# A two-layer attention kernel on eight cores: the first three k/q projections as plain fp32 matmuls, scores directly behind them, value jobs and context load later

## Chip, cores and metric

The kernel runs on the 8 cores of one Trainium2 chip. Each core takes two of the sixteen batch elements and the whole set of weights; the cores exchange nothing. The metric is the device time of the slowest core in microseconds (us). Before the change it is 262.13 us, the median of 3 runs (261.67 to 262.37). A difference under 0.3% can't be told from no change here.

## The reference, cut to what matters

Layer 0 is a self-attention (16 heads of 64, d_model 128, 256 positions, whose projection has one weight set for the first 128 positions and another for the rest, and adds a second input u, here the context). Layers 1 and 2 are cross-attentions to the context (16 heads of 128), and an MLP ends it. Everything is float32.

```
for i in range(2):                       # positions 0:128, then 128:256
    h = einsum('od,bdl->bol', Wqkv[i], z[:, :, s:e]) + einsum('od,bdl->bol', Winj[i], u[:, :, s:e])
q, k, v = split(concatenate(h))
prob = softmax(einsum('bndi,bndj->bnij', q + r_w_bias, k) * 0.125)
x = layernorm(Wo @ einsum('bnij,bndj->bndi', prob, v) + bo + z)
...
x = res + _cross_attention(h, xf_1, wq1, bq1, wk1, bk1, wv1, bv1, wo1, bo1, bias_k1, bias_v1)
```

## The kernel before

Matmuls are done in three passes: each fp32 operand is split into a high part (rounded to the reduced type fp32r) and the rest, a low part, and a product is the sum of high times low, low times high and high times high (`three_pass`, lines 144 to 148). Every weight arrives in pieces of 128 x 1024 (512 KB; the first four, `HALVES`, of 128 x 512) in one of four `raw` buffers. For each piece ScalarE writes the high part (`split` of the scalar block, L479), and VectorE the first 448 columns and GpSimd the other 576 of the low part (L692 and L417). TensorE waits for both parts (`wait_split`), and the SP queue loads the next piece into a `raw` buffer when the split of the piece four places ahead of it is done.

The order of everything is written out by hand in tables at the top. `AHEAD` lists the projection jobs ahead of the first attention step, `SELF_STEPS` those that TensorE does in each of the 16 steps of layer 0 (a step is one pair of heads for one batch element), and `SPLIT_AHEAD` and `SPLIT_SELF` say when each piece is split. A job is named by kind: ("k0", p) and ("q0", p) are the keys and queries of head pair p, ("v0", half, c, b) the values of half the heads for positions 128c to 128c+127 and batch element b. The piece ("qk", p) feeds q0 p and k0 p.

In a step s of TensorE's program come the scores (`scores0`, L970), the first job of the step, the transposes of the step before (L985), the weighted values of two steps before (L1000), the other jobs, and for even steps an output product. On VectorE a step is: copy of transposed probabilities, av_lo in even steps, the two row maxima of the step's scores (L803), the low part of a q0 or k0 job of the step before (L702 or L706), the piece's split if `SPLIT_SELF` has one (L692), then reciprocals and the scaling of probabilities. On ScalarE it is: copy of the transposed probabilities, the high part of q0 or k0, the split, four exponentials (L571), and the copies of the value jobs out of PSUM (L498). A waiting instruction holds up all behind it on its engine.

The last word on who waits in a step is in these lines of TensorE's and VectorE's code:

```
for job in SELF_STEPS[s][:1]:
    project(job)                 # TensorE: directly behind scores0(s); waits for the job's split
...
dve.wait_ge(s0_done, 2 * s + x + 1)  # VectorE: maxima of step s wait for scores0(s); the split stands behind them
```

Of the kernel before, what the change touches and what calls it, by code (L numbers as in the profile page):

```python
# [27 lines left out]
P = 128  # L28
# [18 lines left out]
HALVES = [("k", 0), ("q", 0), ("k", 1), ("q", 1)]  # L47
SPLIT_AHEAD = HALVES[:3] + [("v0", 0, 0), ("v0", 0, 1)] + HALVES[3:]
SPLIT_SELF = {0: [("qk", 2)], 1: [("wo0",)], 2: [("qk", 3)], 3: [("v0", 1, 0)], 4: [("qk", 4)], 6: [("qk", 5)],
              7: [("v0", 1, 1)], 8: [("qk", 6)], 10: [("qk", 7)], 12: [("kv", 0, 0)], 13: [("kv", 0, 1)], 14: [("kv", 0, 2)],  # L50
# [15 lines left out]
STEPS = H + 4  # L66
PIECES = SPLIT_AHEAD + in_steps(SPLIT_SELF, UNITS) + SPLIT_BRIDGE + in_steps(SPLIT_CROSS[0], STEPS) + SPLIT_BETWEEN
PIECES += in_steps(SPLIT_CROSS[1], STEPS)
WHOLE = [piece for piece in PIECES if piece not in HALVES]
NUMBER = {piece: i for i, piece in enumerate(PIECES)}  # L70
HELD = ("wo0", "qo")
SHORT = [x for x in PIECES if x[0] not in HELD]
LONG = [x for x in PIECES if x[0] in HELD]
RAW_SLOTS, SHORT_SLOTS, LONG_SLOTS = 4, 5, 4
WARM_UPS, WARM_NORM, WARM_TRANSPOSED = 9, 9, 5
HI_ACT = 1024
# [11 lines left out]
FILL = [[(kind, ly, j) for j in range(H // 2) for kind in "KV"] for ly in range(LAYERS)]  # L88
AHEAD = [("k0", 0), ("q0", 0), ("k0", 1), ("v0", 0, 0, 0), ("v0", 0, 0, 1)]
SELF_STEPS = [[] for _ in range(UNITS)]  # L90
for _s in range(UNITS):
# [3 lines left out]
    if _b == 1 and _p + 2 < PAIRS:  # L95
        SELF_STEPS[_s].append(("k0", _p + 2))
for _s, _v in ((0, (0, 1, 0)), (1, (0, 1, 1)), (4, (1, 0, 0)), (6, (1, 0, 1)), (8, (1, 1, 0)), (9, (1, 1, 1))):
    SELF_STEPS[_s].insert(0, ("v0", *_v))
# [58 lines left out]
def build(nc, d, out):  # L157
    with ExitStack() as ctx:
# [36 lines left out]
        def from_spare(*shape):  # L195
# [103 lines left out]
        def bank_of(n):  # L299

            return (PJ + TB + [AVB])[n] if n < len(AHEAD) else PJ[n % 2]

# [43 lines left out]
        @block.sync  # L346
        def _(sp):
            loaded = 0

            def load(count):  # L350

                nonlocal loaded
                for i in range(loaded, min(loaded + count, len(PIECES))):
# [4 lines left out]
                    src = d["w_halves"][HALVES.index(PIECES[i])] if PIECES[i] in HALVES else d["w"][WHOLE.index(PIECES[i])]  # L358
                    sp.dma_start(raw[i % RAW_SLOTS][:, 0:columns(PIECES[i])], src).then_inc(raw_in[i % RAW_SLOTS], 16)
                    loaded = i + 1  # L360

            def load_out_bias(n):

                wait(sp, bias_added, n)
                if n == 0:

                    sp.wait_ge(zu_lo, 2)
                for b in range(B):
                    sp.dma_start(out_bias[:, b, :], d["out_biases"][n:n + 1].to_broadcast([P, L])).then_inc(out_bias_in, 16)

            sp.dma_start(X[:], d["x"].rearrange("b d l -> d b l")).then_inc(x_in, 16)
            load(1)
            sp.dma_start(u_raw[:], d["u"].rearrange("b d l -> d b l")).then_inc(u_in, 16)
            load(1)
            sp.dma_start(small[:], d["small"]).then_inc(small_in, 16)
            load(len(SPLIT_AHEAD) - 2)
            load(1)
            for i, rows in enumerate((shift_rows, shift_off)):
                sp.dma_start(rows, d["value_biases"][i]).then_inc(shift_rows_in, 16)
            sp.dma_start(c_raw[:], d["ctxT"]).then_inc(ctx_in, 16)  # L380
            load(2)
            for s in range(UNITS):
                load(len(SPLIT_SELF.get(s, [])))
                if s == SHIFT_STEP:

                    sp.wait_ge(shift_ready, 1)
                    sp.dma_start(shift_dram, shift_diff).then_inc(shift_stored, 16)
                if s == SHIFT_STEP + 2:
                    sp.wait_ge(shift_stored, 16)
                    load_shift(sp, 0, 0)  # L390
                    load_out_bias(0)
            load(len(SPLIT_BRIDGE) + sum(len(x) for x in SPLIT_CROSS[0].values()))
            load_out_bias(1)
            load(len(PIECES))
            load_out_bias(2)
            for b in range(B):
                sp.wait_ge(y_ready, b + 1)
                sp.dma_start(out[b], X[:, b, :]).then_inc(stored, 16)
            sp.wait_ge(stored, 16 * B)

        @block.gpsimd
        def _(pool):
# [31 lines left out]
            for s in range(UNITS):  # L434
# [28 lines left out]
        def _(act):  # L463
# [79 lines left out]
            act.activation(z_hi[:], X[:], ACT.Copy).then_inc(zu_hi, 1)  # L543
            split(SPLIT_AHEAD[0])
            act.wait_ge(u_in, 16)
            act.activation(u_hi[:], u_raw[:], ACT.Copy).then_inc(zu_hi, 1)
            split(SPLIT_AHEAD[1])
            act.wait_ge(small_in, 16)
            for i, job in enumerate(AHEAD):
                if i + 2 < len(SPLIT_AHEAD):  # L550
                    split(SPLIT_AHEAD[i + 2])
                evac(job)

            for s in range(UNITS):
# [19 lines left out]
                for job in SELF_STEPS[s]:  # L574
                    if job[0] not in ("q0", "k0"):
                        evac(job)
                if s == CONTEXT_STEP:
                    act.wait_ge(ctx_in, 16)
# [100 lines left out]
        def _(dve):  # L679
# [104 lines left out]
            dve.tensor_tensor(z_lo[:], X[:], z_hi[:].bitcast(F32), ALU.subtract).then_inc(zu_lo, 1)  # L784
            split(SPLIT_AHEAD[0])
            dve.wait_ge(zu_hi, 2)
            dve.tensor_tensor(u_lo[:], u_raw[:], u_hi[:].bitcast(F32), ALU.subtract).then_inc(zu_lo, 1)
            split(SPLIT_AHEAD[1])
            dve.wait_ge(small_in, 16)
            for i, job in enumerate(AHEAD):  # L790
                if i + 2 < len(SPLIT_AHEAD):
                    split(SPLIT_AHEAD[i + 2])
                evac(job)

            for s in range(UNITS):
# [116 lines left out]
        @block.tensor  # L912
        def _(pe):
            def project(job):
                n, (kind, *at) = JOB[job], job
# [4 lines left out]
                if kind in ("k0", "q0"):  # L920

                    first = 512 if kind == "q0" and piece_of(job) not in HALVES else 0
                    for c in range(2):
                        pos = slice(P * c, P * c + P)
                        for src, (m_hi, m_lo) in enumerate(((z_hi, z_lo), (u_hi, u_lo))):
                            if n == 0 and c == 0:

                                pe.wait_ge(zu_lo, src + 1)
                            cut = slice(first + 256 * c + P * src, first + 256 * c + P * src + P)
                            ins = three_pass(pe, bank[:, 256 * c:256 * c + 256], hi[:, cut], lo[:, cut], m_hi[:, :, pos],  # L930
                                             m_lo[:, :, pos], src == 0, src == 1)
# [43 lines left out]
            def transposes0(u):  # L975
                for x in range(2):
                    pe.wait_ge((normA_done, normB_done)[x], u + 1)
                    wait(pe, (ptA_ready, ptB_ready)[x], u)
                    if u == 0:

                        pe.wait_ge(k0_lo_ready, 2)
                        pe.wait_ge(v0_ready, 1)
                    for jt in range(2):
# [84 lines left out]
            for job in AHEAD:  # L1068
                project(job)
            pe.wait_ge(small_in, 16)  # L1070
# [189 lines left out]
```

## Time and profile before

| What | us |
|---|---|
| median of 3 runs | 262.13 |
| the profiled execution's own time | 261.61 |
| its span on the slowest core (core 0; the eight: 257.8 to 259.8) | 259.8 |
| TensorE busy (95%) | 247.3 |
| VectorE busy (73%) | 189.4 |
| ScalarE busy (73%) | 189.0 |
| GpSimd busy (37%) | 96.6 |

The span runs from the first to the last instruction of a core; the execution's own time lies 1.8 us above it. Busy shares are means over stages: layer 0 takes about the first 104 us, the bridge with the layer norms ends at about 127 us, and the cross-attentions and the MLP fill the rest. In the profile PE is TensorE's matmuls, DVE VectorE, ACT ScalarE, POOL GpSimd and SP the queue that issues most DMAs.

### The profile page before, as it was taken

The numbers are of one execution on the slowest core, as the hardware profiler recorded it, in microseconds if no ns is written. First come the engines' busy times: TensorE is split into PE (matmuls) and PEld (weight loads), VectorE is DVE, ScalarE is ACT, GpSimd is POOL, SyncE is SP. The second block draws the span as 40 slices with busy tenths as digits, with TensorE's granted clock in tenths as the row PEclk, the third lists the DMA queues.
The fourth block names the chain that finished last, engine by engine and source line by source line (L and its number), as shares of the span: only waits on it lengthen the run. The fifth ranks groups of instructions, "written<-read, shape, count | busy, mean of one in ns | idle before, by whom it ended". The sixth has DMA issues, their size and how long they took to land.

```text
span 259.8 us, 5740 instructions; the slowest of 8 cores (257.8 to 259.8 us)
## 1 busy us (share of the span) xinstructions
PE 247.3 (95%) x1966; PEld 221.8 (85%) x1966; DVE 189.4 (73%) x449; ACT 189.0 (73%) x493; POOL 96.6 (37%) x82
## 2 busy tenths in 40 slices
PE   6699999999999999999999999999699999999895
PEld 6678878787787787889899999999699999998795
DVE  2469896967678896559577888986937899985631
ACT  4579985877669877557977878766568899865480
POOL 2265552444134561524542232622625264600100
PEclk9799999999999999999999999999979999999999
DMA  6997436534020342435673622644724366200001
GB/s 142 274 226 230 136 118 162 45 111 132 0 82 3 122 124 81 126 120 163 160 245 85 161 85 83 186 139 110 174 81 161 86 201 209 38 0 0 3 1 40
DMA packets 10076, 30.18 MB, mean 116 GB/s; under 512 B 1120, under 2 KB 2880, under 8 KB 10048
## 3 DMA queue, kind: packets, MB, share of 16 engines
q1 hardware_dynamic: 9616, 28.25, 38.4%
q10 hardware_dynamic: 432, 1.57, 2.5%
q8 instruction: 16, 0.26, 0.4%
q14 instruction: 12, 0.10, 0.2%
HBM read 29.54 MB, written 0.28 MB: 115 GB/s over the span
## 4 chain that ended last, share of the span: by engine, by line
PE 68%; DVE 11%; ACT 9%; issue 7%; DMA 2%; POOL 1%; SPq 0%; ACTq 0%; DVEq 0%
PE bank L146 16%; PE bank L148 13%; PE bank L147 13%; PE bank L1000 6%; PE bank L970 6%; PE bank L985 5%; PE bank L1126 3%; ACT v_sb L630 3%; PE bank L1045 2%; DMA u_raw<-in_u 2%; PE bank L1036 2%; ACT av_hi L624 2%; DVE av_lo L767 2%; DVE v_sb L779 1%; ACT long_hi L479 1%
## 5 line engine op out<-in xcount | busy, mean ns | idle before, releaser
L417 POOL TENSOR_TENSOR short_lo<-raw,short_hi 128x576 fp32r<-128x576 f32 (+1 forms) x34 | 48.8, 1438 | 57.2 <-ACT short_hi L479 57.2
L417 POOL TENSOR_TENSOR long_lo<-raw,long_hi 128x576 fp32r<-128x576 f32 x17 | 25.2, 1483 | 39.7 <-ACT long_hi L479 39.4
L479 ACT ACTIVATE short_hi<-raw 128x1024 fp32r<-128x1024 f32 (+1 forms) x34 | 34.3, 1011 | 1.5 <-DMA raw<-in_w_halves 1.5
L630 ACT ACTIVATE v_sb<-bank,c_nmax 128x129 f32<-128x129 f32 x64 | 23.0, 366 | 14.1 <-DVE c_nmax L876 13.8
L692 DVE TENSOR_TENSOR short_lo<-raw,short_hi 128x448 fp32r<-128x448 f32 (+1 forms) x34 | 27.5, 810 | 3.3 <-ACT short_hi L479 3.3
L443 POOL TENSOR_TENSOR pB<-pB,rsumB 128x512 f32<-128x512 f32 x16 | 17.0, 1062 | 34.7 <-DVE pA L816 34.7
L146 PE MATMUL bank<-q0h,long_hi 128*128 128x256 f32 x64 | 20.8, 325 | 2.5 <-DVE v_sb L717 2.3
L779 DVE TENSOR_SCALAR v_sb<-v_sb,c_rsum 128x128 f32<-128x128 f32 x64 | 21.4, 376 | 1.1
L571 ACT ACTIVATE pA<-bank,nmaxA 128x256 f32<-128x256 f32 x32 | 14.9, 471 | 9.4 <-DVE nmaxA L803 9.2
L803 DVE TENSOR_REDUCE nmaxA<-bank 128x2 f32<-128x512 f32 x16 | 11.0, 689 | 13.7 <-PE bank L970 13.6
L506 ACT ACTIVATE k_sb<-bank,small 128x256 f32<-128x256 f32 x32 | 13.5, 474 | 9.9 <-PE bank L148 9.8
L1126 PE MATMUL bank<-k_sb,v_sb 128*128 128x129 f32 x128 | 20.2, 281 | 0.2
L1045 PE MATMUL bank<-v_sb 128*128 128x128 f32 x128 | 19.5, 274 | 0.0
L146 PE MATMUL bank<-c_lo,short_hi 128*128 128x256 f32 x64 | 19.1, 299 | 0.0
L146 PE MATMUL bank<-short_lo,c_hi 128*128 128x256 f32 x64 | 18.9, 295 | 0.0
L146 PE MATMUL bank<-long_lo,av_hi 128*128 128x256 f32 x64 | 18.5, 288 | 0.2 <-DVE av_lo L767 0.2
L624 ACT ACTIVATE av_hi<-bank,small 128x256 fp32r<-128x256 f32 x32 | 15.3, 478 | 4.3 <-PE bank L1045 4.3
L148 PE MATMUL bank<-short_hi,c_hi 128*128 128x256 f32 x64 | 18.4, 287 | 0.0
L147 PE MATMUL bank<-short_hi,c_lo 128*128 128x256 f32 x64 | 18.3, 286 | 0.0
L767 DVE SCALAR_TENSOR_TENSOR av_lo<-bank,small,av_hi 128x256 fp32r<-128x256 f32 x32 | 15.3, 479 | 4.0 <-ACT av_hi L624 3.6
L147 PE MATMUL bank<-q0h,long_lo 128*128 128x256 f32 x64 | 18.1, 283 | 0.0
L148 PE MATMUL bank<-q0h,long_hi 128*128 128x256 f32 x64 | 18.0, 282 | 0.0
(162 smaller groups left out, 874.1 us busy)
## 6 DMA issues: line engine op xcount, KB each, us to landing
raw<-in_w SPq DMA_DIRECT2D x47, 512.0 KB, 4.1
raw<-in_w_halves SPq DMA_DIRECT2D x4, 256.0 KB, 5.4
v_sb<-shift_dram ACTq DMA_DIRECT2D x2, 512.0 KB, 5.9
u_raw<-in_out_biases SPq DMA_DIRECT2D x6, 128.0 KB, 8.3
shift<-shift_dram SPq DMA_DIRECT2D x1, 512.0 KB, 6.1
shift<-shift_dram ACTq DMA_DIRECT2D x1, 512.0 KB, 6.6
X<-in_x SPq DMA_DIRECT2D x1, 256.0 KB, 3.0
u_raw<-in_u SPq DMA_DIRECT2D x1, 256.0 KB, 5.8
```

The source lines that it names most:

```text
L146: pe.matmul(out, w_hi, m_lo, start=start, stop=False, skip_group_check=skip)
L147: pe.matmul(out, w_lo, m_hi, start=False, stop=False, skip_group_check=skip)
L148: return pe.matmul(out, w_hi, m_hi, start=False, stop=stop, skip_group_check=skip)
L417: pool.tensor_tensor(lo[:, cut], raw_of(piece)[:, cut], hi[:, cut].bitcast(F32), ALU.subtract).then_inc(split_lo_pool, 1)
L479: act.activation(hi[:, cut], raw_of(piece)[:, cut], ACT.Copy).then_inc(split_hi_act, 1)
L624: act.activation(half_of(av_hi, u), weighted(u), ACT.Identity, bias=param(ly, BIAS_V, h - 4, 1)).then_inc(av_hi_ready, 1)
L630: ins = act.activation(cp[u % 3][:, b, :], SB[u % 2][:, 256 * b:256 * b + P + 1], ACT.Exp, bias=c_nmax[:, u % 3, b:b + 1], accum_out=c_sum ...
L692: dve.tensor_tensor(lo[:, cut], raw_of(piece)[:, cut], hi[:, cut].bitcast(F32), ALU.subtract).then_inc(split_lo_dve, 1)
L767: dve.scalar_tensor_tensor(half_of(av_lo, u), weighted(u), param(ly, BIAS_V, h - 4, 1), half_of(av_hi, u).bitcast(F32), ALU.add, ALU.subtr ...
L779: ins = dve.tensor_scalar(row, row, c_rsum[:, i, b:b + 1], None, ALU.mult)
L1045: ins = pe.matmul(weighted(u)[:, P * b:P * b + P], v_sb[:, b, P * (h - 3):P * (h - 3) + P], cpT[u % 2][:, b, :], start=True, stop=True)
L1126: ins = pe.matmul(SB[u % 2][:, 256 * b:256 * b + P + 1], q_sb[u % 2][:, b, :], k_sb[:, h - 1, b, :], start=True, stop=True)
```

## The change

The first three jobs (k0 0, q0 0, k0 1) no longer use split weights: their halves go by DMA into free columns of `v_sb`, and TensorE multiplies them as plain fp32 with the raw X and u. The value jobs of the first half, two of which stood in `AHEAD`, go into steps 0 and 1, so the scores of step 0 follow directly. The pieces leave the split ring (`RING` is `PIECES` without them), so the four `raw` buffers take other pieces at the start. Of the later pieces, the split of ("wo0",) goes from step 1 to step 4 and that of ("qk", 4) from step 4 to step 5; ("qk", 2) goes from step 0 to step 1. Warm-up matmuls are 7 instead of 9, and 5 new ones stand behind the X half of the first job. The SP queue loads the context behind step 6's transfers, in place of ahead of step 0.

```
-SPLIT_AHEAD = HALVES[:3] + [("v0", 0, 0), ("v0", 0, 1)] + HALVES[3:]
-SPLIT_SELF = {0: [("qk", 2)], 1: [("wo0",)], 2: [("qk", 3)], 3: [("v0", 1, 0)], 4: [("qk", 4)], 6: [("qk", 5)],
+DIRECT = HALVES[:3]
+SPLIT_AHEAD = [("v0", 0, 0)]
+SPLIT_LATE = {0: [("v0", 0, 1)]}
+SPLIT_SELF = {0: [("q", 1)], 1: [("qk", 2)], 2: [("qk", 3)], 3: [("v0", 1, 0)], 4: [("wo0",)], 5: [("qk", 4)], 6: [("qk", 5)],
...
-WARM_UPS, WARM_NORM, WARM_TRANSPOSED = 9, 9, 5
+WARM_UPS, WARM_LOAD, WARM_NORM, WARM_TRANSPOSED = 7, 5, 9, 5
...
-AHEAD = [("k0", 0), ("q0", 0), ("k0", 1), ("v0", 0, 0, 0), ("v0", 0, 0, 1)]
+AHEAD = [("k0", 0), ("q0", 0), ("k0", 1)]
...
-for _s, _v in ((0, (0, 1, 0)), (1, (0, 1, 1)), (4, (1, 0, 0)), (6, (1, 0, 1)), (8, (1, 1, 0)), (9, (1, 1, 1))):
+for _s, _v in ((0, (0, 0, 1)), (0, (0, 0, 0)), (1, (0, 1, 1)), (1, (0, 1, 0)), (4, (1, 0, 0)), (6, (1, 0, 1)), (8, (1, 1, 0)), (9, (1, 1, 1))):
     SELF_STEPS[_s].insert(0, ("v0", *_v))
...
+        direct = [v_sb[:, 1, 512 * i:512 * i + 512] for i in range(len(DIRECT))]
...
             sp.dma_start(X[:], d["x"].rearrange("b d l -> d b l")).then_inc(x_in, 16)
-            load(1)
+            load_direct(0)
             sp.dma_start(u_raw[:], d["u"].rearrange("b d l -> d b l")).then_inc(u_in, 16)
-            load(1)
+            load_direct(1)
             sp.dma_start(small[:], d["small"]).then_inc(small_in, 16)
-            load(len(SPLIT_AHEAD) - 2)
-            load(1)
+            load_direct(2)
+            load(RAW_SLOTS)
...
-            sp.dma_start(c_raw[:], d["ctxT"]).then_inc(ctx_in, 16)
-            load(2)
...
                     load_out_bias(0)
+                    sp.dma_start(c_raw[:], d["ctxT"]).then_inc(ctx_in, 16)
...
             act.activation(u_hi[:], u_raw[:], ACT.Copy).then_inc(zu_hi, 1)
-            split(SPLIT_AHEAD[1])
+            evac(AHEAD[0])
             act.wait_ge(small_in, 16)
-            for i, job in enumerate(AHEAD):
-                if i + 2 < len(SPLIT_AHEAD):
-                    split(SPLIT_AHEAD[i + 2])
-                evac(job)
+            evac(AHEAD[1])
+            split(SPLIT_AHEAD[0])
+            evac(AHEAD[2])
...
+            def project_direct(job):
+
+                n, piece = JOB[job], piece_of(job)
+                bank, w = bank_of(n), direct[DIRECT.index(piece)]
+                pe.wait_ge(direct_in[DIRECT.index(piece)], 16)
+                for src, moving in enumerate((X, u_raw)):
+                    if n == 0:
+                        pe.wait_ge((x_in, u_in)[src], 16)
+                    for c in range(2):
+                        cut = slice(256 * c + P * src, 256 * c + P * src + P)
+                        ins = pe.matmul(bank[:, 256 * c:256 * c + 256], w[:, cut], moving[:, :, P * c:P * c + P],
+                                        start=src == 0 and c == 0, stop=src == 1, skip_group_check=True)
+                    if n == 0 and src == 0:
+
+                        keep_warm(WARM_LOAD)
+                ins.then_inc(proj_done, 1)
...
             for job in AHEAD:
-                project(job)
+                project_direct(job)
```

VectorE changes like ScalarE at the start, and all three splitting engines split ("v0", 0, 1) at the end of step 0.

**TensorE's order at the start, now.** L1051 are the warm-ups, L936 the direct jobs (the weights lie in `v_sb`), L998 the scores of step 0, L149 the first pass of the first value job.

```order
L1051 MATMUL bank<-mean_w,ones 128x128 x6
L936 MATMUL bank<-X,v_sb 128x256 [waits x_in,direct_in0]
...
L1051 MATMUL bank<-mean_w,ones 128x128 x5
L936 MATMUL bank<-u_raw,v_sb 128x256 [waits u_in]
...
L936 MATMUL bank<-X,v_sb 128x256 [waits direct_in1]
...
L936 MATMUL bank<-X,v_sb 128x256 [waits direct_in2]
...
L998 MATMUL bank<-k0l,q0h 128x256 [waits k0_lo_ready,q0_ready,small_in]
...
L149 MATMUL bank<-short_lo,z_hi 128x512 [waits q0_ready,zu_lo,split_lo_pool,split_lo_dve]
```

The direct jobs wait for DMAs alone; the first wait for a split now stands behind the scores of step 0, at a value job.

**VectorE in step 5, before** (from the copy of transposed probabilities to the scaling).

```order
L727 COPY pTA<-bank 128x512 [waits av0_done,t0_done]
L803 TENSOR_REDUCE nmaxA<-bank 128x2 [waits s0_done]
L803 TENSOR_REDUCE nmaxB<-bank 128x2 [waits s0_done]
L702 SCALAR_TENSOR_TENSOR q0l<-bank,small,q0h 128x512 [waits q0_hi_ready]
L812 RECIPROCAL rsumA<-sumsA 128x2 [waits exp0_done]
```

**VectorE in step 5, now.**

```order
L739 COPY pTA<-bank 128x512 [waits av0_done,t0_done]
L813 TENSOR_REDUCE nmaxA<-bank 128x2 [waits s0_done]
L813 TENSOR_REDUCE nmaxB<-bank 128x2 [waits s0_done]
L714 SCALAR_TENSOR_TENSOR q0l<-bank,small,q0h 128x512 [waits q0_hi_ready]
L704 TENSOR_TENSOR short_lo<-raw,short_hi 128x448 [waits split_hi_act]
L822 RECIPROCAL rsumA<-sumsA 128x2 [waits exp0_done]
```

The low part of ("qk", 4), L704, stands now in step 5 behind both maxima, which wait for the scores of step 5.

**TensorE in step 5, now** (L998 its scores, L149 the first pass of job k0 4, which reads ("qk", 4)).

```order
L151 MATMUL bank<-av_hi,long_hi 128x512
L998 MATMUL bank<-k0l,q0h 128x256 [waits exp0_done,k0_lo_ready,q0_ready]
...
L998 MATMUL bank<-k0h,q0h 128x256 x2
L149 MATMUL bank<-z_lo,short_hi 128x256 [waits k0_lo_ready,split_lo_pool,split_lo_dve]
L150 MATMUL bank<-z_hi,short_lo 128x256
```

This order is that of before: k0 4 follows the scores of step 5 directly. What moved is the split that it reads.

## Rows read from the trace of the kernel before

**Rows 1.** Busy by stretch, core 0: us, PE (x), PEld, DVE, ACT, POOL, clock, DMA, GB/s.
```profile
18.00:22.00 4.00, 4.00 (x32) 3.45 (x34) 3.12 (x7) 3.92 (x12) 1.43 (x1) 1.00 0.90 264
...
80.00:100.00 20.00, 20.00 (x173) 15.67 (x170) 17.73 (x40) 17.57 (x52) 10.42 (x9) 1.00 0.30 91
```

**Rows 2.** TensorE timeline, core 0, value jobs ahead and scores: start, us, instruction, [idle].
```profile
14.96 0.47 PE L146 MATMUL bank<-short_lo,z_hi 128*128 128x512 f32 x1 [0.55 <-POOL short_lo L417]
17.87 0.38 PE L970 MATMUL bank<-k0l,q0h 64*128 64x256 f32 x2
21.81 0.39 PE L970 MATMUL bank<-k0l,q0h 64*128 64x256 f32 x2
22.71 0.50 PE L146 MATMUL bank<-short_lo,z_hi 128*128 128x512 f32 x1
26.60 0.39 PE L970 MATMUL bank<-k0l,q0h 64*128 64x256 f32 x2
```

**Rows 3.** ScalarE timeline, core 0: what the first transfers release, [idle before, releaser].
```profile
4.30 0.61 ACT L479 ACTIVATE short_hi<-raw 128x512 fp32r<-128x512 f32 x1
7.52 0.63 ACT L546 ACTIVATE u_hi<-u_raw 128x512 fp32r<-128x512 f32 x1 [2.60 <-DMA u_raw<-in_u]
8.71 0.63 ACT L479 ACTIVATE short_hi<-raw 128x512 fp32r<-128x512 f32 x1 [0.56 <-DMA raw<-in_w_halves]
10.24 0.63 ACT L479 ACTIVATE short_hi<-raw 128x512 fp32r<-128x512 f32 x1 [0.91 <-DMA raw<-in_w_halves]
```

**Rows 4.** ScalarE timeline, core 1: it waits for the first whole piece.
```profile
11.68 1.06 ACT L479 ACTIVATE short_hi<-raw 128x1024 fp32r<-128x1024 f32 x1 [0.38 <-DMA raw<-in_w]
```

**Rows 5.** TensorE timeline, core 0: plain fp32 matmuls of 128 columns, early and late.
```profile
1.17 4.09 PE L1024 MATMUL bank<-mean_w,ones 128*128 128x128 f32 x18 [1.17 <-POOL ones L405]
133.62 0.61 PE L1045 MATMUL bank<-v_sb 128*128 128x128 f32 x4
134.06 0.38 PE L1036 MATMUL bank<-small,v_sb 128*128 128x128 f32 x2
```

**Rows 6.** GpSimd and ScalarE timelines, core 0: three splits, exponentials of step 0, next copy.
```profile
12.94 4.57 POOL L417 TENSOR_TENSOR short_lo<-raw,short_hi 128x576 fp32r<-128x576 f32 x3 [1.18 <-ACT short_hi L479]
...
19.60 0.47 ACT L571 ACTIVATE pA<-bank,nmaxA 128x256 f32<-128x256 f32 x1
...
21.42 0.61 ACT L498 ACTIVATE v_sb<-bank 128x512 f32<-128x512 f32 x1
```

**Rows 7.** Step 5, core 0: TensorE's scores and job k0 4, then VectorE.
```profile
42.16 0.39 PE L970 MATMUL bank<-k0l,q0h 64*128 64x256 f32 x2
43.07 0.39 PE L146 MATMUL bank<-z_lo,short_hi 128*128 128x256 f32 x1
...
43.17 0.69 DVE L803 TENSOR_REDUCE nmaxA<-bank 128x2 f32<-128x512 f32 x1 [2.26 <-PE bank L970]
45.03 0.15 DVE L812 RECIPROCAL rsumA<-sumsA 128x2 f32<-128x2 f32 x1
```

**Rows 8.** VectorE timeline, core 0: splits of 448 columns in steps 3 and 6.
```profile
33.90 0.62 DVE L692 TENSOR_TENSOR short_lo<-raw,short_hi 128x448 fp32r<-128x448 f32 x1
49.74 0.98 DVE L692 TENSOR_TENSOR short_lo<-raw,short_hi 128x448 fp32r<-128x448 f32 x1
```

**Rows 9.** TensorE behind its longest later wait, core 0: timeline, then a stretch (us, busy, clock).
```profile
188.23 0.36 PE L146 MATMUL bank<-q0h,long_hi 128*128 128x256 f32 x1 [1.98 <-DVE v_sb L717]
190.00:192.00 2.00, 2.00 (x12) 0.50 0.53 203
```

**Rows 10.** The same wait and stretch on core 2.
```profile
187.88 0.36 PE L146 MATMUL bank<-q0h,long_hi 128*128 128x256 f32 x1 [1.98 <-DVE v_sb L717]
190.00:192.00 2.00, 2.00 (x19) 1.00 0.61 229
```

**Rows 11.** Spans and mean granted clock of these two cores.
```profile
core 0: 259.8 us, clock 0.987
...
core 2: 258.2 us, clock 1.000
```

More of the change, by code:

```diff
@@ L66 @@
 STEPS = H + 4
-PIECES = SPLIT_AHEAD + in_steps(SPLIT_SELF, UNITS) + SPLIT_BRIDGE + in_steps(SPLIT_CROSS[0], STEPS) + SPLIT_BETWEEN
-PIECES += in_steps(SPLIT_CROSS[1], STEPS)
+RING = SPLIT_AHEAD + in_steps({s: SPLIT_SELF.get(s, []) + SPLIT_LATE.get(s, []) for s in range(UNITS)}, UNITS) + SPLIT_BRIDGE
+RING += in_steps(SPLIT_CROSS[0], STEPS) + SPLIT_BETWEEN + in_steps(SPLIT_CROSS[1], STEPS)
+PIECES = DIRECT + RING
 WHOLE = [piece for piece in PIECES if piece not in HALVES]
-NUMBER = {piece: i for i, piece in enumerate(PIECES)}
+NUMBER = {piece: i for i, piece in enumerate(RING)}
 HELD = ("wo0", "qo")
-SHORT = [x for x in PIECES if x[0] not in HELD]
-LONG = [x for x in PIECES if x[0] in HELD]
+SHORT = [x for x in RING if x[0] not in HELD]
+LONG = [x for x in RING if x[0] in HELD]
 RAW_SLOTS, SHORT_SLOTS, LONG_SLOTS = 4, 5, 4
-WARM_UPS, WARM_NORM, WARM_TRANSPOSED = 9, 9, 5
+WARM_UPS, WARM_LOAD, WARM_NORM, WARM_TRANSPOSED = 7, 5, 9, 5
 HI_ACT = 1024
@@ L225, in build @@
         shift_in = [sem(f"shift_in{i}") for i in range(2)]
+        direct_in = [sem(f"direct_in{i}") for i in range(len(DIRECT))]
         (x_in, u_in, small_in, ctx_in, out_bias_in, stored, const, split_hi_act, split_hi_dve, split_lo_dve, split_lo_pool,
@@ L299, in bank_of @@
         def bank_of(n):
-            return (PJ + TB + [AVB])[n] if n < len(AHEAD) else PJ[n % 2]
+            return (PJ + TB)[n] if n < len(AHEAD) else PJ[n % 2]
         def wait_emptied(eng, n):
@@ L352, in load @@
                 nonlocal loaded
-                for i in range(loaded, min(loaded + count, len(PIECES))):
+                for i in range(loaded, min(loaded + count, len(RING))):
                     if i >= RAW_SLOTS:
@@ L357, in load, with load_direct @@
                             sp.wait_ge(split_lo_pool, i - RAW_SLOTS + 1)
-                    src = d["w_halves"][HALVES.index(PIECES[i])] if PIECES[i] in HALVES else d["w"][WHOLE.index(PIECES[i])]
-                    sp.dma_start(raw[i % RAW_SLOTS][:, 0:columns(PIECES[i])], src).then_inc(raw_in[i % RAW_SLOTS], 16)
+                    src = d["w_halves"][HALVES.index(RING[i])] if RING[i] in HALVES else d["w"][WHOLE.index(RING[i])]
+                    sp.dma_start(raw[i % RAW_SLOTS][:, 0:columns(RING[i])], src).then_inc(raw_in[i % RAW_SLOTS], 16)
                     loaded = i + 1
+            def load_direct(i):
+                sp.dma_start(direct[i], d["w_halves"][i]).then_inc(direct_in[i], 16)
             def load_out_bias(n):
@@ L367, in load_out_bias @@
                     sp.wait_ge(zu_lo, 2)
+                    sp.wait_ge(proj_done, len(AHEAD))
                 for b in range(B):
@@ L391, in _ @@
                     load_out_bias(0)
+                    sp.dma_start(c_raw[:], d["ctxT"]).then_inc(ctx_in, 16)
             load(len(SPLIT_BRIDGE) + sum(len(x) for x in SPLIT_CROSS[0].values()))
             load_out_bias(1)
-            load(len(PIECES))
+            load(len(RING))
             load_out_bias(2)
@@ L443, in _ @@
                 pool.tensor_tensor(probs[1][b][:], probs[1][b][:], factor, ALU.mult).then_inc(normB_done, 1)
+                for piece in SPLIT_LATE.get(s, []):
+                    split(piece)
                 if s == SHIFT_STEP - 2:
@@ L543, in _ @@
             act.activation(z_hi[:], X[:], ACT.Copy).then_inc(zu_hi, 1)
-            split(SPLIT_AHEAD[0])
             act.wait_ge(u_in, 16)
             act.activation(u_hi[:], u_raw[:], ACT.Copy).then_inc(zu_hi, 1)
-            split(SPLIT_AHEAD[1])
+            evac(AHEAD[0])
             act.wait_ge(small_in, 16)
-            for i, job in enumerate(AHEAD):
-                if i + 2 < len(SPLIT_AHEAD):
-                    split(SPLIT_AHEAD[i + 2])
-                evac(job)
+            evac(AHEAD[1])
+            split(SPLIT_AHEAD[0])
+            evac(AHEAD[2])
             for s in range(UNITS):
@@ L576, in _ @@
                         evac(job)
+                for piece in SPLIT_LATE.get(s, []):
+                    split(piece)
                 if s == CONTEXT_STEP:
@@ L784, in _ @@
             dve.tensor_tensor(z_lo[:], X[:], z_hi[:].bitcast(F32), ALU.subtract).then_inc(zu_lo, 1)
-            split(SPLIT_AHEAD[0])
             dve.wait_ge(zu_hi, 2)
             dve.tensor_tensor(u_lo[:], u_raw[:], u_hi[:].bitcast(F32), ALU.subtract).then_inc(zu_lo, 1)
-            split(SPLIT_AHEAD[1])
+            evac(AHEAD[0])
             dve.wait_ge(small_in, 16)
[L790 to L793, printed above, removed]
+            evac(AHEAD[1])
+            split(SPLIT_AHEAD[0])
+            evac(AHEAD[2])
             for s in range(UNITS):
@@ L820, in _ @@
                         evac(job)
+                for piece in SPLIT_LATE.get(s, []):
+                    split(piece)
                 if s == CONTEXT_STEP:
@@ L925, in project @@
                         for src, (m_hi, m_lo) in enumerate(((z_hi, z_lo), (u_hi, u_lo))):
-                            if n == 0 and c == 0:
-                                pe.wait_ge(zu_lo, src + 1)
                             cut = slice(first + 256 * c + P * src, first + 256 * c + P * src + P)
@@ L933, in project @@
                     _, c, b = at
+                    if job == V0_ORDER[0]:
+                        pe.wait_ge(zu_lo, 2)
                     pos = slice(P * c, P * c + P)
@@ L981, in transposes0 @@
                         pe.wait_ge(k0_lo_ready, 2)
-                        pe.wait_ge(v0_ready, 1)
                     for jt in range(2):
```

## The prediction

> **What bounds the kernel now.** I read the table of busy time by stretches first. From 18 to 100 us, in all seven stretches I asked for (first and last in [rows 1]), TensorE is busy for the whole length, and the list of waits shows not one on it there. So in layer 0 TensorE is the bound: a microsecond that its queue starts earlier comes back at the end, and a new wait on it is paid in full. Next I read TensorE's timeline at the start [rows 2]: the scores of step 0 begin at 17.87 us, those of step 1 at 21.81 and those of step 2 at 26.60. From step 2 to step 15 the change leaves TensorE's jobs as they are. What it wins at the start is therefore what it takes off 26.60; what it loses is any wait that it puts behind that point.
>
> **The start, part by part** (core 0, the slowest, as in the profiled execution).
>
> *Arrivals.* X, three weight halves, u and the small table stay in the same order on SP's queue, and the first whole piece, ("v0", 0, 0), still follows them. I keep their times: X and the first half by 4.30, u 7.52, second half 8.71, third half 10.24 [rows 3], the first whole piece 11.68, taken from core 1, which waits for it [rows 4]. The pieces behind it now need no free buffer, so they can only come sooner.
>
> *Direct jobs.* A plain fp32 call shows as two records. Four records of 128 columns take 0.44 us late in the kernel; the 18 records at the start take 4.09 us, 0.23 each, twice as long [rows 5]. A job has four calls of 256 columns: 1.76 us at the later rate, 3.6 at the early one. Seven warm-up calls (0.45 each) from 1.17 end at 4.35; the X half of the first job, the five extra warm-ups and the wait for u fill the time to 7.6. Then the u half (0.88) ends at 8.5, the second job runs from 8.8 to 10.55, the third to 12.3. Its evacuations run beside the third job, so the scores of step 0 start at 12.35, 5.5 us earlier than before.
>
> *Value jobs.* Two jobs that stood ahead now come behind these scores. They took 17.87 − 14.96 = 2.91 us, 1.46 each [rows 2], and they don't vanish. ("v0", 0, 0) lands at 11.7; ScalarE's high part takes 1.06 [rows 4], GpSimd's low part 4.57/3 = 1.52 [rows 6], so it is ready at 14.35. The scores take 22.71 − 21.81 = 0.90 [rows 2] and end at 13.25: a new wait of 1.1 us. The two value jobs end at 17.3. Job q0 1 needs the bank of the first value job; ScalarE empties it behind the exponentials. VectorE's first maximum stands behind its part of that piece (0.62 to 0.98 [rows 8], from 12.8) and the low part of k0 1 (about 0.62, a third of 45.03 − 43.17 [rows 7]), and starts at 14.2; so the exponentials run from 14.85 and take 21.42 − 19.60 = 1.82 [rows 6], and the copy ends at 17.3. It just fits. With the scores (0.90) and one value job (1.46) taken off 21.81 − 17.87 = 3.94, q0 1 costs 1.58 and ends at 18.9; the scores of step 1 end at 19.8. The next value job reads ("v0", 0, 1): ScalarE's split of it stands behind both copies, from 17.85 to 18.9, GpSimd's ends at 20.45. That is a second wait, of 0.7 us. From 22.71 to 26.60 there were a value job, the transposes and k0 2, 3.89 us; with the extra value job 5.35. So the scores of step 2 start at 20.5 + 5.35 = 25.9, **0.7 us earlier than before**. The bounds: without either wait and without the idle time, 12.35 + 0.90 + 2.91 + 1.58 + 0.90 + 5.35 = 24.0, a gain of 2.6; with the direct jobs largely at the early rate the third ends near 14.5 or 15, the same chain moves by 1.5, and the scores of step 2 come at 27.4, a loss of 0.8. I take 0.7, since it follows the landing of the first whole piece, and slower direct jobs would first eat into that 1.1 us wait.
>
> **Step 5.** Job k0 4 follows the scores of step 5 directly, at 43.07 [rows 7], and reads ("qk", 4). Its split stood in step 4; now it stands in step 5, on VectorE behind both maxima and q0l. The maxima wait for those very scores: the first starts at 43.17, and VectorE is through with q0l at 45.03, where the split now begins. Alone it takes 0.62, beside a GpSimd split 0.98 [rows 8]. With 0.05 of handover, k0 4 can start at 45.7 to 46.1 in place of 43.07: **a new wait of 2.65 to 3.0 us** on the bound engine, with all of TensorE's queue behind it. ScalarE makes its high part ahead of the step's exponentials, and so while VectorE is at the maxima; GpSimd's 1.52 [rows 6] follows that and would have to start after 44.1 to be the last. I expect it over before VectorE's begins, so I take 0.62 and 2.65. The Trainium skill (Perfetto Trace Analysis, Optimizing Scalar/DVE Operations) says that GpSimd and VectorE share a read port of SBUF, so that work moved between them may gain nothing; by that rule with both splits at once the wait would be 3.0 and the sum 0.35 more. The 0.98 row agrees, the 0.62 row shows the piece alone.
>
> *Clock.* The longest later wait, 1.98 us on core 0, is followed by matmuls at the granted clock 0.50, its lower level (1.2 GHz): 12 in two microseconds [rows 9]. On core 2 the same wait is followed by 19 at 1.00, 2.4 GHz [rows 10]. From the end of that wait core 0 takes 259.8 − 188.23 = 71.6 us, core 2 258.2 − 187.88 = 70.3 [rows 10, 11]: half clock cost 1.3 us. Two of the eight cores lost it. The wait of step 5 is longer, so I bound this term by 0 and 1.3; the slowest core already carries one such loss, and whether the slowest now carries two is about even: 0.65. The Trainium skill (Perfetto Trace Analysis, Matmul Optimizations) wants matmuls back to back in batches, since TensorE scales with its use; by it each core would lose, and the sum would have 1.3. Six cores disagree here.
>
> *Edits at no cost.* The split of ("wo0",) moves to step 4, where it replaces an equal one; its product is the last work of that step. The context load now stands on SP behind the step 6 transfers, and nothing needs it before step 11. SP's other loads still run three to four pieces ahead of the splits; were they late, each would cost its landing. The removed splits of three halves free ScalarE, VectorE and GpSimd, which were no bound; their time appears above only through the chain to ("v0", 0, 0).
>
> **Sum.** −0.7 + 2.65 + 0.65 = +2.6 us. Against the profiled execution's own 261.61 that is 264.2; its time lies 0.5 under the median of the runs, 262.13, and against that the prediction is **264.7 us**. The case's own range is 263.0 (gain 1.8 and no clock loss) to 266.5 (no gain, 3.0, and 1.3).
>
> **Rivals.**
> - *Even.* The two waits among the value jobs don't arise, because the pieces land sooner with four free buffers. The gain is 2.6, the step 5 wait takes 2.65 back, no clock is lost: 262.1. For it: core 0 is not the first to receive its data. Against: the first whole piece had a buffer before too. Chance 0.11.
> - *Faster.* The moved value jobs fall into time in which TensorE would wait, and the whole 5.5 us by which the scores come earlier is kept: 262.13 − 5.5 + 2.65 = 259.3. The place is steps 0 to 4; it decides from a gain of 3.5 us on, where 0.8 us (0.3%, about what a measurement can tell from no change) is left over step 5. Against: TensorE has no wait in these steps [rows 1] that two jobs of 1.46 could fill. Chance 0.05.
> - *Cold throughout.* The early matmuls stay at the early rate and the wait of step 5 costs the clock as well: +0.8 + 3.0 + 1.3 = +5.1, 267.2. For it: the first 18 records run at half the later rate [rows 5], and more waits come now in steps 0, 1 and 5. Against: five extra warm-ups cover the wait for u. Chance 0.12.
>
> The forecast itself has 0.72. Slower by over 0.3% (above 262.9) come the forecast and the cold case, 0.84; the even case gives 0.11 within 0.3%; faster has 0.05. The range from 262.0 to 266.8 takes in the even case and the forecast's bounds and leaves out the faster case and most of the cold one.
>
> **What would show it.** In the changed profile the scores of step 0 should start near 12.4 us on TensorE, with a wait for GpSimd's or VectorE's short_lo of about 1 us behind them; the scores of step 2 near 25.9. In step 5 the list of waits should name TensorE's first pass waiting for VectorE's short_lo, some 2.65 us long, as the longest between 18 and 100 us. If that wait is absent, or if the scores of step 2 start before 23 us, the prediction is wrong. If the wait is there and the time still falls, then TensorE was not the bound behind it.

## Result and the profile after

The changed kernel takes **267.19 us**, the median of 4 runs (266.87 to 267.89), against 262.25 for the kernel before beside it: ratio 1.0186, interval 1.0167 to 1.0205. The change costs 4.9 us; the prediction had 2.6, and its range ended at 266.8. Medians here and below leave out one run of e2 (287.2 us) and one of e6 (291.6), in which cores of one die ran at a lower granted clock. The profiled execution took 266.87 us, its span is 265.1 on core 7, the slowest.

The spans and granted clocks of three cores, and the page's line of the clock granted to TensorE in 40 slices of 6.6 us:

```profile
core 0: 262.5 us, clock 0.993
...
core 2: 264.6 us, clock 0.986
...
core 7: 265.1 us, clock 0.981
```
```profile
PEclk9999998599999999999999999999979999999999
```

The 8 and the 5 are the slices from 39.8 to 53 us, step 5 of layer 0. The 7 at 192 to 199 is the wait in the bridge between the cross-attentions, which the kernel before has too [rows 9].

The list of TensorE's waits on core 7 from 12 us on (us in total, times, longest):

```profile
PE bank L149 <- issue: 2.6, 3, 1.3
PE bank L149 <- DVE short_lo L704: 2.6, 1, 2.6
PE bank L149 <- DVE v_sb L729: 2.3, 2, 1.9
```

The second line is new and is the wait that the prediction named. The first is made of the two new waits at the start and a short one later; the third is the bridge.

**The start.** TensorE's timeline on core 7, the third direct job first, against [rows 2]:

```profile
10.77 1.03 PE L936 MATMUL bank<-X,v_sb 128*128 128x256 f32 x4
11.63 1.03 PE L936 MATMUL bank<-u_raw,v_sb 128*128 128x256 f32 x4
12.69 0.39 PE L998 MATMUL bank<-k0l,q0h 64*128 64x256 f32 x2
14.83 0.47 PE L149 MATMUL bank<-short_lo,z_hi 128*128 128x512 f32 x1 [1.16 <-issue]
19.19 0.39 PE L998 MATMUL bank<-k0l,q0h 64*128 64x256 f32 x2
21.43 0.47 PE L149 MATMUL bank<-short_lo,z_hi 128*128 128x512 f32 x1 [1.26 <-issue]
26.67 0.39 PE L998 MATMUL bank<-k0l,q0h 64*128 64x256 f32 x2
```

The scores of step 0 come 5.2 us earlier than on core 0 before, and those of step 2 at 26.67 in place of 26.60: all of it is gone again by step 2. On the mean of the eight cores the scores of step 2 come at 27.21, against 26.56 before. GpSimd's splits, core 7:

```profile
12.89 2.60 POOL L427 TENSOR_TENSOR short_lo<-raw,short_hi 128x576 fp32r<-128x576 f32 x2 [11.77 <-ACT short_hi L491]
...
19.49 3.23 POOL L427 TENSOR_TENSOR short_lo<-raw,short_hi 128x576 fp32r<-128x576 f32 x2 [0.96 <-ACT short_hi L491]
```

Each value job starts 1.94 us after the start of the GpSimd split that it reads (12.89 to 14.83, 19.49 to 21.43), while VectorE's parts were done at 13.46 and 20.06. Each of these GpSimd splits takes 1.84 us, so it ends 0.1 us ahead of the job. The profile names no releaser here ("issue"), but by these times GpSimd's part was the last. This was to be read before as well: GpSimd began at 12.94 [rows 6] and the first value job at 14.96 [rows 2], 2.02 us later. The mean of the record of three, 1.52, hid it, because the record merges two sizes. Its first split, of 576 columns, takes 1.87 us; with shapes kept apart, core 0 before, the other two are (mean ns behind the comma):

```profile
L417 POOL TENSOR_TENSOR short_lo<-raw,short_hi 128x576 fp32r<-128x576 f32 x1 | 1.8, 1822 | 0.0
L417 POOL TENSOR_TENSOR short_lo<-raw,short_hi 128x288 fp32r<-128x288 f32 x1 | 0.9, 949 | 0.0
```

**Step 5.** TensorE on core 7, then VectorE and GpSimd, against [rows 7]:

```profile
42.23 0.39 PE L998 MATMUL bank<-k0l,q0h 64*128 64x256 f32 x2
45.77 0.58 PE L149 MATMUL bank<-z_lo,short_hi 128*128 128x256 f32 x1 [2.56 <-DVE short_lo L704]
46.15 0.41 PE L150 MATMUL bank<-z_hi,short_lo 128*128 128x256 f32 x1
52.07 0.39 PE L998 MATMUL bank<-k0l,q0h 64*128 64x256 f32 x2
```
```profile
43.23 0.69 DVE L813 TENSOR_REDUCE nmaxA<-bank 128x2 f32<-128x512 f32 x1 [2.27 <-PE bank L998]
44.44 0.74 DVE L714 SCALAR_TENSOR_TENSOR q0l<-bank,small,q0h 128x512 fp32r<-128x512 f32 x1
45.10 0.62 DVE L704 TENSOR_TENSOR short_lo<-raw,short_hi 128x448 fp32r<-128x448 f32 x1
...
43.34 1.40 POOL L427 TENSOR_TENSOR short_lo<-raw,short_hi 128x576 fp32r<-128x576 f32 x1 [1.50 <-ACT short_hi L491]
```

The maxima start when the scores are there, the split follows q0l at 45.10, alone (GpSimd is through at 44.74), and k0 4 follows it at 45.77. From the scores to that job it is 45.77 − 42.23 = 3.54 us against 43.07 − 42.16 = 0.91 before: 2.63 more. But then the step does not go on at its old speed. The scores of step 6, core 0 before:

```profile
46.59 0.39 PE L970 MATMUL bank<-k0l,q0h 64*128 64x256 f32 x2
```

From the scores of step 5 to those of step 6 it took 46.59 − 42.16 = 4.43 us there; here it is 52.07 − 42.23 = 9.84. Of the 5.41 between them 2.63 is the wait and **2.78 the clock behind it**. Windows (us, length, TensorE busy, granted clock, DMA, GB/s) on core 7, then on core 0, which has the same wait of 2.56 us:

```profile
46.00:48.00 2.00, 2.00 (x10) 0.50 0.23 74
48.00:50.00 2.00, 2.00 (x12) 0.50 0.34 98
50.00:52.00 2.00, 2.00 (x10) 0.54 0.88 351
...
46.00:48.00 2.00, 2.00 (x17) 1.00 0.48 59
48.00:50.00 2.00, 2.00 (x22) 1.00 0.46 81
```

Core 7 stays at the lower level, 1.2 GHz, for some 6 us; core 0 keeps 2.4 GHz and takes 7.05 us. Over the eight cores the step takes 7.04 and 7.05 (no loss, two cores), 8.41 to 8.67 (1.4 to 1.6 lost, five cores) and 9.84. The sum of the span against core 0 before: +0.07 at the start, +2.63 wait, +2.78 clock, −0.18 from step 6 to the end: +5.3.

### The profile page after: what moved, and what is told of

The parts are those of the page before. It is cut to its first block, busy times and chain, and to the rows that moved or that the text cites. A ratio compares the mean times of both kernels' runs of the same rounds, so it can differ in the third digit from the quotient of the medians.

```text
span 265.1 us, 5713 instructions; the slowest of 8 cores (262.5 to 265.1 us)
## 1 busy us (share of the span) xinstructions
PE 250.1 (94%) x1960; PEld 223.2 (84%) x1960; DVE 186.5 (70%) x446; ACT 187.4 (71%) x490; POOL 93.7 (35%) x79
## 4 chain that ended last, share of the span: by engine, by line
PE 68%; DVE 12%; ACT 8%; issue 8%; DMA 3%; SPq 0%; ACTq 0%; DVEq 0%
PE bank L149 15%; PE bank L151 13%; PE bank L150 12%; PE bank L1027 6%; PE bank L1012 6%; PE bank L998 6%; PE bank L1153 3%; DMA v_sb<-in_w_halves 3%; ACT v_sb L642 2%; PE bank L1072 2%; PE bank L1063 2%; ACT av_hi L636 2%; DVE av_lo L779 2%; PE bank L936 1%; DVE v_sb L791 1%
## 5 line engine op out<-in xcount | busy, mean ns | idle before, releaser
L427 POOL TENSOR_TENSOR short_lo<-raw,short_hi 128x576 fp32r<-128x576 f32 (+1 forms) x31 | 45.9, 1485 | 66.9 <-ACT short_hi L491 66.8
L491 ACT ACTIVATE short_hi<-raw 128x1024 fp32r<-128x1024 f32 (+1 forms) x31 | 32.4, 1048 | 0.0
L704 DVE TENSOR_TENSOR short_lo<-raw,short_hi 128x448 fp32r<-128x448 f32 (+1 forms) x31 | 24.0, 774 | 3.4 <-ACT short_hi L491 3.4
L149 PE MATMUL bank<-q0h,long_hi 128*128 128x256 f32 x64 | 21.0, 328 | 2.5 <-DVE v_sb L729 2.3
L149 PE MATMUL bank<-c_lo,short_hi 128*128 128x256 f32 x64 | 19.1, 299 | 0.0
L149 PE MATMUL bank<-short_lo,c_hi 128*128 128x256 f32 x64 | 18.8, 294 | 0.0
L149 PE MATMUL bank<-long_lo,av_hi 128*128 128x256 f32 x64 | 18.4, 288 | 0.2 <-DVE av_lo L779 0.2
```

The lines of the kernel that those rows point to most:

```text
L149: pe.matmul(out, w_hi, m_lo, start=start, stop=False, skip_group_check=skip)
L427: pool.tensor_tensor(lo[:, cut], raw_of(piece)[:, cut], hi[:, cut].bitcast(F32), ALU.subtract).then_inc(split_lo_pool, 1)
L491: act.activation(hi[:, cut], raw_of(piece)[:, cut], ACT.Copy).then_inc(split_hi_act, 1)
L704: dve.tensor_tensor(lo[:, cut], raw_of(piece)[:, cut], hi[:, cut].bitcast(F32), ALU.subtract).then_inc(split_lo_dve, 1)
```

## Experiments

Two questions stood open, each with two theories. Does the place of the ("qk", 4) split make nearly all of the loss, or does the start? And is about half of the loss in step 5 the clock, which a filled wait would give back, or is all of it waiting? Fills are plain matmuls whose results nobody reads (e3, e5 to e9).

**e1_qk4_step4**: the change, with that split back in step 4.

```
-SPLIT_SELF = {0: [("q", 1)], 1: [("qk", 2)], 2: [("qk", 3)], 3: [("v0", 1, 0)], 4: [("wo0",)], 5: [("qk", 4)], 6: [("qk", 5)],
+SPLIT_SELF = {0: [("q", 1)], 1: [("qk", 2)], 2: [("qk", 3)], 3: [("v0", 1, 0)], 4: [("wo0",), ("qk", 4)], 6: [("qk", 5)],
```

> The changed kernel with the split of (qk, 4) back in step 4, behind that of (wo0). Theory A (the late split is the loss: 2.65 us of waiting in step 5 and 1.4 to 2.8 us of half clock behind it): the wait in step 5 is gone, no half clock follows, and the time falls by 4.0 to 5.4 us from 267.2, to between 261.8 and 263.2. Rival B (the start loses time as well: the scores of step 2 come at 26.0 to 28.5 us on the eight cores, against 25.9 to 27.5 before): the wait is gone but 1 us or more stays, 263.3 to 264.5. Rival C (a second split in step 4 makes ScalarE or VectorE the bound there): a new wait in step 4 or 5 of about 1 us.

Measured: 263.03 us (12 runs), ratio 1.0028 [1.0011, 1.0046]. No TensorE wait is left between 30 and 100 us, and the step takes its 4.43 us on every core. TensorE on core 0, the first value job and step 5, and a window at the start (us, length, then PE, PEld, DVE, ACT, POOL busy, clock, DMA, GB/s):

```profile
14.97 0.47 PE L149 MATMUL bank<-short_lo,z_hi 128*128 128x512 f32 x1 [1.59 <-issue]
...
43.94 0.39 PE L998 MATMUL bank<-k0l,q0h 64*128 64x256 f32 x2
44.85 0.39 PE L149 MATMUL bank<-z_lo,short_hi 128*128 128x256 f32 x1
...
48.37 0.39 PE L998 MATMUL bank<-k0l,q0h 64*128 64x256 f32 x2
```
```profile
16.00:18.00 2.00, 2.00 (x6) 1.53 (x5) 0.74 (x4) 1.17 (x5) 0.37 (x1) 0.50 0.94 254
```

The place of one split is worth 267.19 − 263.03 = 4.2 us. Without it the change is still some 0.3% slower, at the edge of what can be told from no change; so the start shows no gain in this form. On cores 0 and 5 half clock follows the first wait at the start (1.59 us here, then the window at 0.50), and the scores of step 1 come 8.5 us behind those of step 0, against 6.5 to 7.0 on the others.

**e2_late_split_alone**: the kernel before, with only the later splits moved as in the change.

```
-SPLIT_SELF = {0: [("qk", 2)], 1: [("wo0",)], 2: [("qk", 3)], 3: [("v0", 1, 0)], 4: [("qk", 4)], 6: [("qk", 5)],
+SPLIT_SELF = {0: [("qk", 2)], 2: [("qk", 3)], 3: [("v0", 1, 0)], 4: [("wo0",)], 5: [("qk", 4)], 6: [("qk", 5)],
```

> The kernel before, with only two entries of the split table moved as in the change: (wo0) from step 1 to step 4 and (qk, 4) from step 4 to step 5. Theory A: a wait of 2.65 us for VectorE's short_lo in step 5 and half clock behind it on most cores: 262.25 + 2.65 + 1.4 to 2.8 = 266.3 to 267.7. Rival B (half of the loss comes from the new start): only 264.5 to 265.5.

Measured: 267.42 us (3 runs), ratio 1.0207 [1.0171, 1.0243]. The slowest core, 6, timeline and window:

```profile
42.26 0.39 PE L970 MATMUL bank<-k0l,q0h 64*128 64x256 f32 x2
45.80 0.58 PE L146 MATMUL bank<-z_lo,short_hi 128*128 128x256 f32 x1 [2.56 <-DVE short_lo L692]
52.13 0.39 PE L970 MATMUL bank<-k0l,q0h 64*128 64x256 f32 x2
```
```profile
46.00:48.00 2.00, 2.00 (x10) 0.50 0.63 160
```

The same wait and the same half clock make the step 9.87 us long on this core, without any change at the start. The loss needs nothing else. Half clock "on most cores" was expected; it followed on three of the eight (3, 5 and 6), and the other five took 7.05 or 7.06. One core is enough, since the slowest sets the time. The interval of e2 overlaps that of the whole change, so what the start adds to the full change can't be told from these two.

**e3_warm_step5**: the change, with TensorE's wait in step 5 filled. The step's scores are followed by a short wait for the transposed probabilities, so that the bank is free, and 11 plain matmuls.

```
+if s == 5:
+    pe.wait_ge(ptA_ready, 4)
+    for _ in range(11):
+        pe.matmul(TB[0][:, 0:P], ones[:], mean_w[:], start=True, stop=True)
```

> The changed kernel with 11 plain matmuls of 128 columns (0.22 us each, 2.4 us in all) on a free bank in TensorE's program of step 5, ahead of job k0 4. Theory A with the clock as its second half: the wait for short_lo shrinks to about 0.2 us, k0 4 still starts about 2.65 us late, but no half clock follows on any core, and the time falls by 1.4 to 2.8 us, to between 264.4 and 265.8. Rival (the half clock comes from something else in steps 5 and 6, such as the load of all eight cores): no change, 267.2.

Measured: 265.52 us, ratio 1.0125 [1.0093, 1.0156]. Core 2, timeline and windows:

```profile
43.97 0.39 PE L998 MATMUL bank<-k0l,q0h 64*128 64x256 f32 x2
44.88 2.72 PE L1104 MATMUL bank<-mean_w,ones 128*128 128x128 f32 x22
47.51 0.39 PE L149 MATMUL bank<-z_lo,short_hi 128*128 128x256 f32 x1
51.03 0.39 PE L998 MATMUL bank<-k0l,q0h 64*128 64x256 f32 x2
```
```profile
46.00:48.00 2.00, 2.00 (x19) 1.90 (x18) 1.86 (x7) 1.63 (x8) 0.48 (x1) 1.00 0.80 136
```

The job k0 4 comes as late as without the fill, 3.54 us behind the scores. But every core stays at 1.00 there, and the step takes 7.04 to 7.06 us on all eight. So the wait alone costs 265.52 − 263.03 = 2.5 us of the median and the clock behind it 267.19 − 265.52 = 1.7: the theory that all is waiting falls.

**e4_both_splits_early**: e1, and ScalarE splits ("v0", 0, 1) between the two value copies of step 0 in place of behind both.

```
+late = iter(SPLIT_LATE.get(s, []))
...
-for piece in SPLIT_LATE.get(s, []):
-    split(piece)
+        for piece in late:
+            split(piece)
```

> e1 and in addition ScalarE's split of (v0, 0, 1) between the two value copies of step 0 in place of behind both. Theory A plus the second start wait: TensorE's wait ahead of the first value job of step 1 (1.3 to 2.1 us in the changed kernel) falls by about 1.2 us, and the scores of step 2 start that much earlier than in e1: 1.2 us under e1, between 260.6 and 262.0. Rival (GpSimd, busy with the probabilities of step 0, is what ends the wait): no gain over e1.

Measured: 262.26 us (12 runs), ratio 1.0005 [0.9978, 1.0031]. The way from the scores of step 1 to those of step 2 falls from 7.5 us to 6.2 to 6.6, as the second wait goes or shrinks to 0.2 to 0.3 us. But half clock now follows the first wait on cores 3, 5 and 6, and takes it back there. So the time missed the 260.6 to 262.0 that was expected, and the intervals of e4 and e1 overlap. Core 3, ScalarE at the first whole piece, then TensorE and a window:

```profile
12.71 1.06 ACT L491 ACTIVATE short_hi<-raw 128x1024 fp32r<-128x1024 f32 x1 [1.42 <-DMA raw<-in_w]
...
15.78 0.77 PE L149 MATMUL bank<-short_lo,z_hi 128*128 128x512 f32 x1 [2.54 <-issue]
```
```profile
16.00:18.00 2.00, 2.00 (x5) 1.59 (x6) 1.23 (x6) 1.59 (x8) 0.44 (x1) 0.50 0.37 66
```

The piece lands at 12.71 on this core, a microsecond later than the 11.68 of [rows 4], and the wait behind the scores is 2.54 us in place of 1.16.

**e5_fill_start_5** and **e6_fill_start_8**: e4, with 5 or 8 matmuls behind the scores of step 0.

```
+if s == 0:
+    for _ in range(8):
+        pe.matmul(TB[1][:, 0:P], ones[:], mean_w[:], start=True, stop=True)
```

> e4 with 5 plain matmuls of 128 columns (1.1 us at full clock) on a free bank behind the scores of step 0, in the first start wait. Theory: what is left of the loss at the start is half clock behind that wait (on four of e4's cores the stretch from the scores of step 0 to those of step 1 is 8.4 to 10.6 us long, against 6.3 to 6.8 on the others). Then that stretch is under 7 us on nearly all cores and the time falls 0.5 to 1.5 us under e4's 262.3: 260.8 to 261.8. Rival (the slowest core is set by the arrival of the first whole piece, not by the clock): no gain.

> The same with 8 matmuls (1.8 us at full clock). If the clock decides, the same as e5 within 0.5 us: the fill runs over the end of the shorter waits by up to 0.6 us, and the longer ones are better covered. If the arrival alone decides, 0.3 to 0.6 us slower than e4.

Measured: 261.46 us, ratio 0.9983 [0.9958, 1.0009] with 5 (12 runs), and 261.89, ratio 0.9982 [0.9968, 0.9997] with 8 (11 runs). No core falls to half clock behind the first wait in either. (In e4 it was three cores, not the four that the expectation of e5 counts.) With 8 the first two scores lie 7.05 to 7.09 us apart on all cores and those of step 2 come at 25.15 to 26.09. Core 0:

```profile
12.80 2.05 PE L1104 MATMUL bank<-mean_w,ones 128*128 128x128 f32 x16
14.61 0.48 PE L149 MATMUL bank<-short_lo,z_hi 128*128 128x512 f32 x1
18.97 0.39 PE L999 MATMUL bank<-k0l,q0h 64*128 64x256 f32 x2
```

So a start with direct jobs no longer loses if neither its second wait nor its clock loss is there. Whether it gains is not shown: 0.2% is under the 0.3% that can be told from no change. That is all that is left of the 5.2 us by which its scores come earlier.

**e7_before_fill_u**: the kernel before, with 8 warm-up matmuls between the X and u parts of its first job, to see whether a warm clock alone would have mended its start.

```
+if n == 0 and c == 0 and src == 0:
+    keep_warm(8)
```

> The kernel before with 8 such matmuls between the X part and the u part of its first job, in the wait for u. Theory (the start is bound by arrival and split of the first whole piece, in the kernel before too): the early three-pass jobs run at full clock for longer, but the value jobs still wait for GpSimd's short_lo to about 14.5 us or later, and the gain is 0 to 0.8 us: 261.4 to 262.3. Rival (the early jobs at half clock are the bound, and plain fp32 was a way round them): 1.4 us or more are gained, under 260.9.

Measured: 262.64 us (12 runs), ratio 1.0017 [0.9994, 1.004]: no gain, and above the 261.4 to 262.3 that was expected. TensorE at the first value job, core 0, shows why:

```profile
15.23 0.47 PE L146 MATMUL bank<-short_lo,z_hi 128*128 128x512 f32 x1 [0.81 <-POOL short_lo L417]
```

From 6 to 14 us six cores now stay at 1.00; before, five fell to 0.50 to 0.54 in that stretch. But on seven cores TensorE then waits at this job, 0.79 to 2.35 us, for the first whole piece's split; before, only cores 0 and 6 waited there (0.55 and 0.26). So that piece comes last as soon as the early jobs are faster, and a warm clock alone does not mend the start.

**e8_e6_fill_bridge** and **e9_before_fill_bridge**: e6, and the kernel before, each with 8 warm-ups in the bridge wait of [rows 9].

```
+if ly == 0:
+    keep_warm(8)
```

> e6 with 8 plain matmuls of 128 columns in the other long wait, 1.98 us for VectorE's v_sb between the two cross-attentions. In the kernels so far two to six of the eight cores ran at half clock behind it and took 1.2 to 1.3 us longer. If the clock is what such a wait costs beside itself, no core loses it now, the start of the wait and its end stay, and the slowest core gains 0.8 to 1.3 us: 260.6 to 261.1. If the 1.2 to 1.3 us came from elsewhere: 261.9.

> The kernel before with the same 8 matmuls in that wait alone. Clock theory: the slowest core gains 0.5 to 1.3 us, 260.8 to 261.6. Otherwise 262.1. Together with e8 it tells how much of e8's gain has to do with the change at all.

Measured on one chip: e8 260.92 us, ratio 0.9958 [0.9941, 0.9975]; e9 261.29, ratio 0.9976 [0.9962, 0.9991] (12 runs each). No core of either falls to half clock there; in e6 four of eight did. Core 6 of e8, timeline, and the window behind (columns as in e1):

```profile
187.71 1.95 PE L1052 MATMUL bank<-mean_w,ones 128*128 128x128 f32 x16
189.85 0.36 PE L149 MATMUL bank<-q0h,long_hi 128*128 128x256 f32 x1 [0.20 <-DVE v_sb L730]
```
```profile
190.00:192.00 2.00, 2.00 (x18) 2.00 (x19) 0.13 (x1) 1.15 (x2) 0.00 (x0) 1.00 0.27 84
```

e8 is faster than both kernels. Some 0.8 us of its 1.2 come from the bridge and have nothing to do with the change, as e9 shows. The intervals of e8 and e9 overlap, so the rest rests on e6 and is not shown clear of the noise.

## Why the prediction was off

- **TensorE as the bound, and the sign.** Held. The new wait was paid in full: e1 gives it back, and e2 makes it alone.
- **The wait of step 5, 2.65 us.** Held: 2.63 on core 7, by the mechanism and at the place that the prediction named, with GpSimd's part over before VectorE's began. It is the longest wait between 18 and 100 us.
- **The clock, 0.65 us, bounded at 1.3.** This is the step that failed. It was 2.78 us on the slowest core; that makes 2.1 of the 2.7 us by which this core's +5.3 exceeds the forecast's +2.6, and the start below makes most of the rest. Two parts of it were wrong. "Two of the eight cores lost it" was carried over from a wait of 1.98 us, and behind this one of 2.56 six lost it (three in e2). And the bound of 1.3 came from one stretch in which the clock rose again soon; here core 7 stayed at 0.50 to 0.54 for three windows of 2 us. Since the time is that of the slowest core, the worst of the eight counts, not "about even". e3 confirms the cause: the same delay with the clock kept up takes 7.04 to 7.06 us on all cores. The Trainium skill (Perfetto Trace Analysis, Matmul Optimizations), which wants matmuls back to back in batches, pointed the right way. For six cores of the changed kernel, the slowest among them, it was so, with 0.50 behind the gap; for two with the same gap, and for five in e2, it was not.
- **The start, −0.7 us.** It was +0.07 on core 7, and +0.65 on the mean of the eight. The mechanism held: scores of step 0 at 12.69 (12.35 was expected), 0.86 us for a half of a direct job (0.88), a first wait of 1.16 (1.1) and a second (1.26, for 0.7). The term that was mis-sized is GpSimd's split: 1.52, a mean over whole and half pieces, where it takes 1.84 and 1.94 passed from its start to the job that it releases. The prediction reckoned with two splits at once for VectorE in step 5 and not for GpSimd here. It comes twice in the chain, and 2 × 0.42 is the 0.8 by which the scores of step 2 came after the 25.9 expected. On the other cores these scores came at 25.98 to 28.53 (25.93 to 27.45 before). On cores 2 and 4 (28.53 and 28.02) half clock behind the start's first wait adds to it.
- **Edits at no cost.** Held as far as the profile shows: from the scores of step 6 to the end core 7 needs 213.03 us against 213.21 on core 0 before, both with half clock behind the bridge.
- **Rivals.** *Even* and *Faster* are out: both waits among the value jobs arose, and of the 5.2 us nothing was left at step 2. *Cold throughout* gave 267.2, which is the time measured, but by luck and not by its terms: it had the early rate at the start (+0.8), a wait of 3.0 and a clock loss of 1.3, where core 7 shows full rate at the direct jobs, +0.07, 2.63 and 2.78. What it had right is that the wait costs the clock as well.

## What to carry to other kernels

If TensorE needs a split, and the split stands behind work that itself waits for TensorE in the same step, it is late by that whole round trip; put it one step ahead. Where a wait on TensorE can't be avoided, count what its clock takes behind it, on the worst core, and try cheap matmuls in the gap. A merged record's mean is not the duration of its first instruction, as it can hold other sizes: read it with shapes kept apart, or take the distance from its start to what it released.

## What the runs showed of the hardware

The same wait, 2.56 us after the same matmuls, leaves one core at full clock and another at half for some 6 us: 0, 1.4 to 1.6 or 2.8 us on the cores of one run. It followed on six of eight cores in the changed kernel and on three of eight in e2. In the bridge half clock followed on 2 of 8 cores before and on 6 of 8 after, core 7 with a wait of 1.93 us among them, and at the start it followed one of 1.59 (e1, core 0) and not one of 1.65 (core 6 of the same run). Matmuls that fill the gap kept the clock at 1.00 on every core in step 5 (e3), in the bridge (e8, e9) and behind the first wait at the start (e5, e6). What decides between two cores with equal waits was not tried and stays open.

Where VectorE's and GpSimd's splits overlap, the one that began second took longer. At the start of the changed kernel (core 7) VectorE's began at 12.84 and took 0.62 us, GpSimd's began at 12.89 and took 1.84; in step 5, beside VectorE's maxima, GpSimd's took 1.40. In step 6 before, GpSimd's began first, at 48.82, and took 1.42, and VectorE's, from 49.74, took 0.98 [rows 8]. No run varied this alone.

A plain fp32 call of 256 columns took 0.43 us (two in 0.86, the direct job above). The three passes of a split product of the same size take 0.36, one start to the next on core 7 of the changed kernel:

```profile
18.02 0.28 PE L149 MATMUL bank<-u_lo,short_hi 128*128 128x256 f32 x1
18.14 0.28 PE L150 MATMUL bank<-u_hi,short_lo 128*128 128x256 f32 x1
...
18.38 0.28 PE L149 MATMUL bank<-z_lo,short_hi 128*128 128x256 f32 x1
```

So a direct job, four such calls, costs TensorE some 0.3 us more than a split one, and saves its splits.
